# Dummy matmuls behind six score units of the first attention phase

## The diff under test

Behind each of the score units 1 to 6 of phase 0, TensorE issues seven matmuls of 128 columns (bf16, 128 x 128 stationary and moving) into the first 128 columns of `values_out`. Ahead of them it waits until VectorE has read the projection of image 1 out of that bank.

```diff
+WARM_UNITS = 6
 WARM = {
+    "unit": 7,
     "start": 36, "project": 23, ("f2.rs1", 1): 0, ("f2.out1", 1): 0, ("moe.tr1", 1): 20, ("moe.lg1", 1): 4,
     "turn": 35, "hidden": 0, "sums": 13,
 }
...
         for slot in range(SLOTS):
             for d, u in phase_of(slot):
                 score(d, u)
+                if d == 0 and 1 <= u <= WARM_UNITS:
+
+                    pe.wait_ge(proj_low[1], 1)
+                    keep_warm("unit")
             for d, i in items(VALUE_SLOTS, slot):
                 values(d, i)
             for p in pieces(slot):
```

## What the kernel has to compute

```python
def reference(x, ...):
    h = group_norm(x, ...)                      # x: (16, 32, 32, 64)
    q, k, v = nin(h, wq, bq), nin(h, wk, bk), nin(h, wv, bv)
    w = softmax(einsum("bhwc,bHWc->bhwHW", q, k) * 64 ** -0.5)   # 1024 x 1024 per image
    x = x + nin(einsum("bhwHW,bHWc->bhwc", w, v), wo, bo)
    t = to_tokens(x)
    t = t + causal_attention(layernorm(t), Wq, Wk, Wv)
    t = t + expert_choice_ffn(layernorm(t), gate_w, gate_b, weight1, weight2)   # 32 experts, top 8 tokens
    return from_tokens(t)
```

## Where the time went without the edit

| | us |
|---|---|
| median of 3 runs | 163.64 (163.19 to 163.82) |
| profiled execution, span of its slowest core (core 0) | 163.3 |
| spans of its other cores | 158.4 to 161.8 |
| core 0: TensorE busy | 141.5 (87%) |
| core 0: VectorE busy | 100.2 (61%) |
| core 0: ScalarE busy | 70.0 (43%) |
| core 0: GpSimd busy | 53.6 (33%) |

### Profiler output for the unedited kernel

One profiled execution on the slowest core, in us unless ns is written; L12 is line 12 of the kernel. 1 busy time (PEld: TensorE's weight loads), 2 busy tenths in 40 slices (PEclk: granted clock), 3 DMA queues, 4 the chain that ended last, 5 costly groups with the idle time before them and its releaser, 6 DMA issues.

```text
span 163.3 us, 2733 instructions; the slowest of 8 cores (158.4 to 163.3 us)
## 1 busy us (share of the span) xinstructions
PE 141.5 (87%) x965; PEld 85.3 (52%) x965; DVE 100.2 (61%) x290; ACT 70.0 (43%) x135; POOL 53.6 (33%) x55
## 2 busy tenths in 40 slices
PE   7379974969999999999999987999999778869890
PEld 7259632635545436243555443754665363668690
DVE  0147798997769654973678943789564853176121
ACT  2235793432524415459453377354373312144100
POOL 8307160033235460437780410371530526100000
PEclk9955799585599999999999999999999955699998
DMA  5789999300000000000000000000000000000005
GB/s 114 165 166 214 194 209 199 76 0 0 0 0 0 4 0 2 0 0 0 0 4 0 2 0 0 6 0 0 4 0 0 0 0 2 4 0 0 4 6 129
DMA packets 9568, 6.13 MB, mean 38 GB/s; under 512 B 4938, under 2 KB 9546, under 8 KB 9554
## 3 DMA queue, kind: packets, MB, share of 16 engines
q1 hardware_dynamic: 8290, 5.25, 16.2%
q10 hardware_dynamic: 1264, 0.71, 1.9%
HBM read 5.43 MB, written 0.52 MB: 36 GB/s over the span
## 4 chain that ended last, share of the span: by engine, by line
PE 70%; DVE 10%; ACT 10%; DMA 4%; issue 3%; SPq 0%; ACTq 0%; DVEq 0%
PE values_out L822 15%; PE scores L803 9%; PE maxima_in L777 8%; PE scores L805 7%; DMA x_sb<-in_x 4%; ACT probs L1045 4%; PE proj_ps L733 4%; PE values_out L829 3%; PE maxima_in L749 3%; DVE maxima L1360 3%; PE fin_ps L711 2%; PE fin_ps L741 2%; PE fin_ps L756 1%; DVE queries_lo L1352 1%; PE proj_ps L939 1%
## 5 line engine op out<-in xcount | busy, mean ns | idle before, releaser
L1045 ACT ACTIVATE probs<-scores 128x512 f32<-128x512 f32 (+3 forms) x62 | 31.1, 517 | 38.9 <-PE scores L805 36.5
L1360 DVE TENSOR_REDUCE maxima<-maxima_in 128x1 f32<-128x512 f32 (+3 forms) x62 | 34.1, 580 | 8.9 <-PE maxima_in L777 8.3
L803 PE MATMUL scores<-queries_lo,keys_hi 72*128 72x512 f32 (+3 forms) x62 | 27.3, 440 | 2.8 <-DVE queries_lo L1352 1.4
L554 POOL TENSOR_TENSOR prob_sum<-prob_sum,probs 128x1024 f32<-128x1024 f32 (+2 forms) x11 | 22.2, 2017 | 22.6 <-DVE prob_sum L554 12.3
L777 PE MATMUL maxima_in<-keys,queries 128*128 128x512 f32 (+3 forms) x62 | 24.2, 432 | 1.8 <-DVE maxima L1360 1.4
L805 PE MATMUL scores<-queries,keys 128*128 128x512 f32 (+3 forms) x62 | 23.9, 385 | 0.0
L803 PEld LDWEIGHTS scores<-queries_lo,keys_hi 72*128 72x128 f32 x62 | 12.6, 204 | 15.0 <-ACT probs L1045 9.5
L822 PE MATMUL values_out<-probs,x_sb 128*64 128x512 f32 x64 | 17.9, 643 | 0.5 <-ACT probs L1045 0.3
L777 PEld LDWEIGHTS maxima_in<-keys,queries 128*128 128x128 f32 x62 | 12.2, 208 | 10.6 <-issue 6.6
L1127 POOL TENSOR_TENSOR ln_rstd<-ln_var,minus_half 128x4 f32<-128x4 f32 (+1 forms) x6 | 8.7, 1442 | 25.0 <-DVE ln_var L1315 18.0
L829 PE MATMUL values_out<-warm 128*128 128x128 bf16 x131 | 12.4, 276 | 1.0 <-DVE warm L1362 1.0
(11 more groups left out here) (211 smaller groups left out, 214.1 us busy)
## 6 DMA issues: line engine op xcount, KB each, us to landing
w_sb<-in_w SPq DMA_DIRECT2D x8, 256.0 KB, 6.9
x_sb<-in_x SPq DMA_DIRECT2D x2, 256.0 KB, 5.6
out<-t_all SPq DMA_DIRECT2D x5, 64.0 KB, 2.0
masks_f<-in_shape_masks ACTq DMA_DIRECT2D x2, 128.0 KB, 5.3
channel_consts<-in_by_channel ACTq DMA_DIRECT2D x2, 121.2 KB, 6.4
out<-t_all ACTq DMA_DIRECT2D x3, 64.0 KB, 2.0
b_sb<-in_b_rows SPq DMA_DIRECT2D x1, 128.0 KB, 2.6
block_rows_sb<-in_block_rows SPq DMA_DIRECT2D x1, 32.0 KB
```

Of the source, the lines that this page charges most:

```text
L554: ins = ops.tensor_tensor(view(total[:, :]), view(base[:, :]), view(new), ALU.add)
L803: pe.matmul(bank, keys_hi[s][n][:, key_cols(t)], queries_lo[s][n][:, columns], start=not masked, stop=False, skip_group_check=masked)
L1045: nc.scalar.activation(probs[:, i % NP, lo:hi], scores[:, (PHASE_START[d] // GRAIN + u) % NST, 0:hi - lo], ACT.Exp, scale=SCALE).then_inc( ...
L1360: V.reduce_max(maxima[s][:, c, h:h + 1], maxima_in[:, p % NM, 0:w * P], AX.X).then_inc(maxima_taken, 1)
```

## Measured

The edit cost 2.4% of the run time.

The changed kernel takes 167.41 us (166.7 to 167.99, 4 runs) against 163.73 us for the kernel before, a ratio of 1.0236 (95% interval 1.0185 to 1.0287). Ratios, mean spans and times at half clock are taken over the undisturbed executions alone, since in some executions the cores of one die run longer at a lower granted clock, and so a ratio differs a little from the quotient of two medians. The profiled execution took 166.7 us, with a span of 164.9 us on its slowest core.

The account below looks back on a forecast made before the run. TensorE, at half its clock, was taken to set the pace where the change acts; on the slowest core 1.1 + 1.1 = 2.2 us, less some 0.4, gave 163.6 + 1.8 = 165.4 us. Predicted 165.2 us, range 162.4 to 167.0.

Parts of the forecast that it names:

- the first three groups cost 1.1 us: Behind units 1 to 3, in the first half-clock stretch: 2.2 us of dummies added, of which about 1.1 remains.
- some 0.4 off the sum for shorter waits: On the slowest core, waits that shrink take some 0.4 us off the 2.2 us the dummies cost.
- a 0.93 us wait for VectorE: On a core at full clock, TensorE's 0.93 us wait swallows most of the 1.2 us of dummies behind units 1 to 3.
- the clock comes back at about the same moment: In the half-clock stretches, displaced real work is done later at double speed, so 2.2 us of dummies leaves about 1.1.
- the groups behind units 4 to 6 cost 1.1 us: In the second half-clock stretch, 36.5 to 46.5 us: 2.2 us of dummies added, of which 1.1 remains.
- dummies behind score units would not buy the clock: TensorE is dense there anyway; the thin stretch from 33 to 39 us, before the second clock fall, gets none.
- The path to the other side: Denser run-up holds every core's clock across the thin stretch: 159 us plus about 2 is 161; faster by over 0.5% given 0.20.

## Looking back

### Why the prediction was right in direction and wrong in size

The prediction's sum ended at 165.4 us; it said 165.2 us with a range up to 167.0. Measured were 167.41 us. It was slower, as forecast, but by 2.4% where 1% was forecast.

**The main cause.** The loss is made in the head of the first attention phase, from its first score matmul to the first matmul on `w_out`, which holds score units 0 to 3. Dummies behind units 1 to 3 alone give a ratio of 1.0224 to the kernel before, as much as the change with 1.0236; dummies behind units 4 to 6 alone give 1.0006. The head grew from 5.36 to 7.69 us, a mean over the eight cores of one execution. What costs there is that the three groups and a stop ahead of the first exceed the lead that TensorE has over VectorE. The stop comes from the wait in the diff: VectorE has not yet read the bank that the first group writes to, and TensorE stands still for 0.29 to 0.89 us.

The cores that kept full clock in the head measure this lead. Before, their heads took 5.08 to 5.16 us. With a stop of 0.88 us and no dummies the head took 5.15 us; with two groups (0.8 us) and a stop of 0.17 it took 5.15; with three groups (1.1 us) and no stop, 5.30; with three groups and a stop of 0.87 us, 2.0 us in all, 6.31. So some 0.9 us is hidden, and what is over comes on top.

Of the two parts, the matmuls are the larger in the time of the kernel. With all 42 dummies but no stop it still took 166.34 us (ratio 1.0187, interval 1.0100 to 1.0273). Without the group behind unit 1, and so almost without the stop, the ratio was 1.0054 (1.0018 to 1.0090), and these two intervals do not meet. The share of the stop, 1.0236 against 1.0187, lies within the intervals. In the head it shows: 7.69 us with it, 6.66 without. But without it all eight cores fell to half clock again behind the head, where four did with it, and units 4 to 7 took 6.14 us instead of 4.88.

**That the first three groups cost 1.1 us, with some 0.4 off the sum for shorter waits.** This is the step that failed: by themselves they cost 2.24% (1.49 to 2.98), some 3.7 us. The sum priced the matmuls and left out the line above them in the diff, the wait for VectorE. It also counted on a 0.93 us wait for VectorE, seen on a full-clock core, to swallow most of 1.2 us of dummies. Without the stop that holds: on the core that kept full clock the head grew by 0.2 us for 1.1 us of dummies. With the stop it does not, as the stop takes up the same 0.93 us: on such a core the head grew by 1.2 us (5.08 to 6.31), and VectorE waited for TensorE for 1.0 us where it had waited for 0.5. On the cores with a spell at half clock, whose heads took 5.4 to 5.7 us before, the prediction halved the price of 2.2 us to 1.1. Without the stop that is about right there, 6.8 to 6.9 us, but the 0.4 us did not come off; with the stop the heads took 7.1 to 8.9. Why the time of the whole kernel lost more than the head, 3.7 us against 2.5 with these three groups alone, stays open.

**That the clock comes back at about the same moment.** It did on some cores; on three the spell at half clock in the head lasted 6.8 us instead of 3.4, and their heads took 8.65 to 8.9 us. In the profiled executions of the three kernels with the stop (the change, the wait alone, the dummies behind units 1 to 3) that spell was longer than 3.4 us on 13 of the 21 cores that had one, and in the other five kernels, the one before among them, on none of 27. What a stop does to the clock was shown by itself: the wait alone, with no dummy, cost 1.07% (0.28 to 1.85, from two executions), and a core then spent 31.0 us at half clock against 23.5. With ten dummies ahead of that wait it was 23.5 us (21.0 in the unchanged kernel's runs beside it). The time was then 164.55 us, a ratio of 1.0057 (1.0021 to 1.0093), and this interval meets the other, so that a gain in the time is not shown. The Trainium skill, "TensorE: Matmul & The Clock Gate", section "Loop structure matters more than you think", shows a wait between matmuls as what takes the clock away; there it is a long wait for a DMA, here stops of 0.29 to 0.89 us went with a longer spell at half clock.

**That the groups behind units 4 to 6 cost 1.1 us.** The size was right where they stand: the time from unit 4 to the first values grew by 1.06 us. But alone they cost nothing in the end, as a later clock fall, which begins 126 to 133 us into the kernel before, became shorter; time at half clock fell from 23.5 to 19.4 us a core. The prediction had nothing on what the shift does 80 us later. Why the later fall shortens was not tried. So the sum had one term far too small and one too large, and that its total came no further off is luck.

**That dummies behind score units would not buy the clock.** Over the whole kernel this held: 22.9 us a core at half clock with the change against 23.5 before, while the cores' mean span went from 160.3 to 163.2 us. Of the eight profiled cores four still fell to half clock between the head and unit 4, the thin stretch, against five before. That dummies inside the thin stretch would have held it was not tried.

**The path to the other side,** 161 us if the clock held on every core, did not come: one core alone kept full clock from 28 to 120 us, and it ended at 161.1 us; the other seven reached 160.1 to 164.9.

### What to carry to other kernels

A dummy matmul needs a bank to write to, and the wait that makes that bank safe has a price of its own, here 1.07% with no dummy at all; price the wait as well, at its place in the order, or use a bank that is already free. TensorE can hide dummies only up to its lead over the engine that it feeds, here some 0.9 us, and a stop eats the same lead. Judge them by the time of the whole kernel over many runs: the change lost 2.4% while a core's time at half clock did not rise, and what one stretch gained another gave back.

### What the runs showed of the hardware

With a stop of TensorE of 0.66 us, in a stretch that was otherwise dense, the granted clock was 0.50 from 32 to 36.5 us where it had been 0.88, and the spell at 1.2 GHz lasted 17.1 us on three of the eight cores. On another core of that execution a stop of 0.88 us did not lengthen the spell of 3.4 us, and a core at full clock kept it through the head with a stop of 0.88 us. Seven matmuls of 128 columns take 0.77 us at 1.2 GHz and 0.41 at 2.4. With the dummies behind units 4 to 6 alone, a delay of 1.1 us at 40 us, the granted clock from 120 to 140 us was 0.83 to 0.91 on the eight cores instead of 0.74 to 0.83. Cores of one execution of the same kernel differ in such spells, and by up to 5 us in their spans.
